# A perceiver block on one core: score maximum over two blocks, high parts exponentiated from shifted scores, biases laid out by the host, new orders

### Which function is being tuned?

```python
x = x + xattn(layernorm(x), ctx, Wq, bq, Wk, bk, Wv, bv)
#   q, k, v = q_in @ Wq + bq, ctx @ Wk + bk, ctx @ Wv + bv
#   softmax(q @ k.T / 16) @ v                        256 x 4096 scores
x = x + self_attn(layernorm(x), w_qkv, ln_w, w_proj)
#   rmsnorm on q and k, 16 heads, causal in windows of 64, softmax, @ w_proj
x = x + ffn(layernorm(x), ...)
#   x_attn = layernorm(x) @ attn_w + attn_b + x;  g = x_attn as (2, 8 experts, 16, 256)
#   h = gelu(g @ w1[e] + b1[e]);  y = h @ w2[e] + b2[e]     256 -> 1024 -> 256
#   gelu(y @ next_w + next_b)
```

### What was edited?

- The running maximum is kept over two blocks of 128 context rows, not four: the first chunk of a group compares its upper half with its lower half, later chunks are taken in two halves. The fold to one block is gone; TensorE transposes both blocks, and VectorE reduces over 256 columns per token tile.
- The high part of a probability is a second exponential of the shifted score, not a rounded copy of the first exponential; the first one, in place, now comes after it.
- The small operations of the shift are done per token tile with a scalar operand; the difference of the maxima has a semaphore of its own. The write of the mean column is split in two in the same way.
- The host repeats the bias rows of the value projection and of both expert layers to 128 partitions, so that the loads are plain.
- Which engine makes which low part, and the orders of all five engines, are new. `low_turned` goes from VectorE (1, 2, 3, 4, 7) and GpSimd (5, 6) to VectorE (1, 3) and GpSimd (2, 4, 5, 6, 7).

```diff
-        TURNED_LOW_POOL, ROWS_LOW_POOL = (5, 6), (1, 4, 7, 6, 5)
-        TURNED_LOW_DVE, ROWS_LOW_DVE = (1, 2, 3, 4, 7), (2, 3)
+        TURNED_LOW_POOL, ROWS_LOW_POOL = (2, 4, 5, 6, 7), (1, 2, 7, 5)
+        TURNED_LOW_DVE, ROWS_LOW_DVE = (1, 3), (3, 4, 6)
...
             def load_b1(g):
                 sp.wait_ge(pv_done, STEP_OF[GROUPS[0][-1], TT - 1] + 1)
-                sp.dma_start(b1_sb[:, g], b1[g * EG:(g + 1) * EG, :].unsqueeze(1).to_broadcast([EG, QUAD, DFF])
-                             ).then_inc(ld_b1, 16)
+                sp.dma_start(b1_sb[:, g], b1_rows[g]).then_inc(ld_b1, 16)
 
             def load_b2(g):
-                sp.dma_start(b2_sb[:, g], b2[g * EG:(g + 1) * EG, :].unsqueeze(1).to_broadcast([EG, QUAD, D])
-                             ).then_inc(ld_b2, 16)
+                sp.dma_start(b2_sb[:, g], b2_rows[g]).then_inc(ld_b2, 16)
...
             def turn_max(g):
-                pe.wait_ge(row_max_ready, g + 1)
+                pe.wait_ge(max_ready, MAXED[GROUPS[g][-1]])
...
                 for t in range(TT):
-                    last = transpose(turn_bank[:, t * P:(t + 1) * P], row_max[:, t * P:(t + 1) * P])
+                    for b in range(2):
+                        last = transpose(turn_bank[:, (2 * t + b) * P:(2 * t + b + 1) * P],
+                                         block_max[:, b, t * P:(t + 1) * P])
...
             def exps(n):
                 wait_less(act, n)
+                if STEPS[n][0]:
+                    wait_high(act, n)
                 A(sc_own(n), sc_own(n), ACT.Exp).then_inc(p_ready, 1)
...
             def high_p(n):
-                act.wait_ge(p_ready, n + 1)
+                wait_less(act, n)
                 if n >= P_RING:
                     act.wait_ge(pv_done, n - P_RING + 1)
-                A(pH[:, n % P_RING], sc_own(n), ACT.Copy).then_inc(high_act, 1)
+                A(pH[:, n % P_RING], sc_own(n), ACT.Exp).then_inc(high_act, 1)
...
             def max_scores(k):
...
-                before = sc_of(first) if k == first + 1 else block_max[:]
-                V.tensor_tensor(block_max[:], S_bank[k % 2], before, ALU.max).then_inc(max_ready, 1)
-
-            def fold_max(g):
-                dve.wait_ge(max_ready, MAXED[GROUPS[g][-1]])
-                if g:
-                    dve.wait_ge(turned_max, g)
-                V.tensor_reduce(row_max[:], block_max[:].rearrange("p b i -> p i b"), AX.X, ALU.max).then_inc(row_max_ready, 1)
+                        dve.wait_ge(turned_max, GROUP_OF[k])
+                    V.tensor_tensor(block_max[:], S[:, 0:2], sc_of(k)[:, 2:JB], ALU.max).then_inc(max_ready, 1)
+                    return
+                for h in range(2):
+                    dve.wait_ge(max_ready, MAXED[k] - 2 + h)
+                    V.tensor_tensor(block_max[:], S[:, 2 * h:2 * h + 2], block_max[:], ALU.max).then_inc(max_ready, 1)
...
-                chain(V.tensor_reduce(own_max[:], turn_bank[:, 0:TOK].rearrange("p (t j) -> p t j", t=TT), AX.X, ALU.max))
...
+                chain(V.tensor_reduce(own_max[:], turn_bank.rearrange("p (t j) -> p t j", t=TT), AX.X, ALU.max))
...
-                chain(V.tensor_scalar(w[:, :, D], w_mean[:, at:at + DC], 1.0 / D, None, ALU.mult))
+                for c in range(DC):
+                    chain(V.tensor_scalar(w[:, c, D:DX], w_mean[:, at + c:at + c + 1], 1.0 / D, None, ALU.mult))
...
+    laid["bv_rows"] = _np.repeat(given["L0_xattn_bv"][None, :], P, axis=0)
+    for n in ("b1", "b2"):
+        laid[f"{n}_rows"] = _np.repeat(given[f"L0_ffn_{n}"], QUAD, axis=0).reshape(2, P, -1)
```

```diff
             max_scores(7)
-            fold_max(1)
-            row_means(wproj_sb, DC, ld_wproj)
+            low_p(3)
+            low_rows(6)
             column_max(1)
...
             second(1, 0, 1)
             second(1, 1, 0)
+            turn_y(0)
             second(1, 1, 1)
             finish(0)
```

More of the change, by code:

```diff
@@ L17, in perceiver_block @@
 def perceiver_block(nc, x_rows, x_turned, ctx_rows, ctx_turned, wq_rows, wk_turned, vectors, weights, xbq,
-                    xbv, next_b, w1, b1, w2, b2, out):
-    D = xbv.shape[0]
+                    bv_rows, next_b, w1, b1_rows, w2, b2_rows, out):
+    D = bv_rows.shape[1]
     TOK = x_turned.shape[1] * P // D
@@ L32, in perceiver_block @@
     STEP_OF = {step: n for n, step in enumerate(STEPS)}
-    MAXED = [sum(1 for j in range(k + 1) if j not in (chunks[0] for chunks in GROUPS)) for k in range(NC)]
+    MAXED = [sum(1 if j in (chunks[0] for chunks in GROUPS) else 2 for j in range(k + 1)) for k in range(NC)]
     MAX_FIRST = (3, 7)
@@ L133, in perceiver_block @@
             pL = sbuf("pL", [P, P_RING, JB, P], F32R, early)
-            block_max = sbuf("block_max", [P, JB, TOK], F32, early)
-            row_max = sbuf("row_max", [P, TOK], F32, early)
+            block_max = sbuf("block_max", [P, 2, TOK], F32, early)
             diagonal = sbuf("diagonal", [P, TOK], F32, early)
@@ L232, in perceiver_block @@
             sem(n) for n in ("turned_low_dve", "turned_low_pool", "rows_low_dve", "rows_low_pool"))
-        s_done, sc_ready, max_ready, row_max_ready, turned_max, shift_ready, diagonal_ready, spread_done = (
-            sem(n) for n in ("s_done", "sc_ready", "max_ready", "row_max_ready", "turned_max", "shift_ready",
+        s_done, sc_ready, max_ready, fall_ready, turned_max, shift_ready, diagonal_ready, spread_done = (
+            sem(n) for n in ("s_done", "sc_ready", "max_ready", "fall_ready", "turned_max", "shift_ready",
                              "diagonal_ready", "spread_done"))
@@ L244, in perceiver_block @@
         LESS_POOL, HIGH_DVE, LOW_POOL = (), (), ()
-        LESS_DVE = (1, 0, 2, 7, 6, 3, 4, 5, 8, 9, 10, 12, 11, 13, 14, 15)
-        HIGH_ACT = (1, 2, 3, 5, 6, 7, 8, 9, 10, 11, 12, 13, 15, 14)
-        LOW_DVE = (2, 1, 3, 5, 6, 7, 8, 9, 10, 11, 12, 13, 14, 15)
-        TURNED_LOW_POOL, ROWS_LOW_POOL = (5, 6), (1, 4, 7, 6, 5)
-        TURNED_LOW_DVE, ROWS_LOW_DVE = (1, 2, 3, 4, 7), (2, 3)
+        LESS_DVE = (0, 6, 2, 1, 7, 5, 4, 3, 8, 9, 10, 13, 11, 12, 14, 15)
+        HIGH_ACT = (2, 1, 3, 5, 6, 7, 8, 9, 10, 11, 12, 13, 14, 15)
+        LOW_DVE = (1, 2, 3, 5, 6, 7, 8, 9, 10, 11, 12, 13, 14, 15)
+        TURNED_LOW_POOL, ROWS_LOW_POOL = (2, 4, 5, 6, 7), (1, 2, 7, 5)
+        TURNED_LOW_DVE, ROWS_LOW_DVE = (1, 3), (3, 4, 6)
         def wait_turned_low(engine, k):
@@ L377, in load_bv @@
             def load_bv():
-                sp.dma_start(bias_row[:], row(xbv).to_broadcast([P, D])).then_inc(ld_bv, 16)
+                sp.dma_start(bias_row[:], bv_rows).then_inc(ld_bv, 16)
             def load_next_b():
@@ L519, in _ @@
             x_rstd()
+            low_turned(2)
             low_rows(1)
+            low_rows(2)
+            low_turned(4)
             low_turned(5)
             low_turned(6)
-            low_rows(4)
+            low_turned(7)
             low_rows(7)
-            low_rows(6)
+            clear_v()
             low_rows(5)
-            clear_v()
             k_power(0)
@@ L899, in _ @@
             project_x(0)
+            turn_stats()
             turn_rstds()
-            turn_stats()
             project_x(1)
@@ L916, in _ @@
             scores_low(3)
-            attn_bias()
             scores_high(4)
             turn_max(0)
+            attn_bias()
             scores_low(4)
+            scores_high(5)
             spread_max(0)
-            scores_high(5)
             scores_low(5)
             scores_high(6)
+            scores_low(6)
             weigh(0, 0)
-            scores_low(6)
             weigh(0, 2)
+            scores_high(7)
             weigh(1, 0)
+            scores_low(7)
             weigh(1, 1)
-            scores_high(7)
-            scores_low(7)
             weigh(1, 2)
@@ L937, in _ @@
             weigh(3, 1)
+            turn_max(1)
             weigh(3, 2)
-            turn_max(1)
             weigh(4, 0)
@@ L942, in _ @@
             weigh(5, 0)
+            weigh(5, 1)
             spread_max(1)
-            weigh(5, 1)
             weigh(5, 2)
@@ L968, in _ @@
             weigh(13, 0)
+            xattn_out(0)
             weigh(13, 1)
-            xattn_out(0)
             weigh(13, 2)
             weigh(14, 0)
+            turn_x1(0)
             weigh(14, 1)
             weigh(14, 2)
-            turn_x1(0)
+            project_k(0)
+            project_q(0)
             weigh(15, 0)
             weigh(15, 1)
-            project_k(0)
             weigh(15, 2)
-            project_q(0)
+            project_v(0)
             turn_an(1)
-            project_v(0)
+            turn_k(0)
+            turn_rstd(0)
+            turn_q(0)
             xattn_out(1)
-            turn_k(0)
-            turn_q(0)
-            turn_rstd(0)
+            self_scores(0, 0)
             turn_x1(1)
-            self_scores(0, 0)
+            self_scores(0, 1)
             project_k(1)
             project_q(1)
-            self_scores(0, 1)
+            turn_a(0, 0)
+            turn_a(0, 1)
```

(202 more changed lines are left out.)

1 line of the change is left out of this document (removed).

### Where does the old version spend its time?

One profiled execution on the slowest core, in us unless ns is written; L12 is line 12 of the kernel. 1 busy time (PEld: TensorE's weight loads), 2 busy tenths in 40 slices (PEclk: granted clock), 3 DMA queues, 4 the chain that ended last, 5 costly groups with the idle time before them and its releaser, 6 DMA issues.

```text
span 130.4 us, 2423 instructions
## 1 busy us (share of the span) xinstructions
PE 112.3 (86%) x922; PEld 87.4 (67%) x922; DVE 81.9 (63%) x185; ACT 58.2 (45%) x102; POOL 24.8 (19%) x32
## 2 busy tenths in 40 slices
PE   6999999995699999499999989998899799008990
PEld 2357999993699998399999867876625345005550
DVE  2404897998599989999989269888544222002041
ACT  4035787977349946088952345454421100001011
POOL 6010051099000099400000131300102000000000
PEclk9999999999689999999999999999999999965797
DMA  2999999699510298603999989999999822210002
GB/s 87 373 387 404 343 304 377 245 400 329 206 59 0 38 327 317 287 5 65 398 413 421 369 222 200 217 240 230 265 421 413 359 111 111 101 49 0 0 0 80
DMA packets 8687, 29.90 MB, mean 229 GB/s; under 512 B 867, under 2 KB 2533, under 8 KB 7653
## 3 DMA queue, kind: packets, MB, share of 16 engines
q1 hardware_dynamic: 8388, 29.24, 65.5%
q10 hardware_dynamic: 288, 0.53, 1.1%
HBM read 29.50 MB, written 0.26 MB: 228 GB/s over the span
## 4 chain that ended last, share of the span: by engine, by line
PE 47%; SPq 21%; DVE 13%; DMA 12%; ACT 2%; issue 2%; DVEq 0%
SPq L333 16%; PE psum L691 13%; DMA b_sb<-in_L_ffn_b 12%; PE psum L546 4%; PE psum L874 4%; PE psum L620 3%; SPq L389 3%; PE psum L624 3%; DVE row_max L1371 3%; PE psum L642 3%; DVE block_max L1365 3%; PE psum L630 3%; PE psum L542 2%; SPq L330 2%; DVE wproj_sb L1438 2%
## 5 line engine op out<-in xcount | busy, mean ns | idle before, releaser
L620 PE MATMUL psum<-gH,t_hl 128*128 128x256 f32 x56 | 12.5, 307 | 0.0
L504 POOL TENSOR_TENSOR root<-base,neg_half 128x1 f32<-128x1 f32 (+1 forms) x8 | 4.6, 585 | 40.7 <-DVE base L1477 22.0
L624 PE MATMUL psum<-gL,t_hl 128*128 128x256 f32 x56 | 11.7, 292 | 0.0
L1168 ACT ACTIVATE wide_b<-psum 128x512 f32<-128x512 f32 x4 | 2.4, 597 | 20.1 <-PE psum L542 20.1
L481 POOL TENSOR_TENSOR c_last<-raw_ctx,c_last 128x1024 fp32r<-128x1024 f32 x4 | 8.7, 2200 | 13.0 <-ACT c_last L1060 13.0
L620 PEld LDWEIGHTS psum<-gH,t_hl 128*128 128x128 f32 x56 | 9.6, 206 | 0.2
L874 PE MATMUL psum<-w_slots,wide_b 128*32 128x256 f32 x128 | 9.3, 432 | 0.0
L624 PEld LDWEIGHTS psum<-gL,t_hl 128*128 128x128 f32 x56 | 9.3, 203 | 0.0
L1568 DVE TENSOR_TENSOR h<-psum,b_sb 128x256 f32<-128x256 f32 x2 | 0.8, 424 | 13.0 <-DMA b_sb<-in_L_ffn_b 7.6
L691 PE MATMUL psum<-c_last,pH 128*128 128x258 f32 (+1 forms) x64 | 9.0, 283 | 0.0
L853 PE MATMUL psum<-w_slots,xaT 128*32 128x512 f32 x64 | 7.9, 598 | 1.0 <-DMA w_slots<-in_L_ffn_w 1.0
(11 more groups left out here) (189 smaller groups left out, 259.2 us busy)
## 6 DMA issues: line engine op xcount, KB each, us to landing
w_slots<-in_L_ffn_w SPq DMA_DIRECT2D x16, 1024.0 KB, 12.4
raw_turned<-in_ctx_turned SPq DMA_DIRECT2D x7, 512.0 KB, 5.8
raw_ctx<-in_ctx_rows SPq DMA_DIRECT2D x7, 512.0 KB, 5.2
w_slots<-in_L_ffn_b SPq DMA_DIRECT2D x2, 512.0 KB
wqkv_sb<-in_weights SPq DMA_DIRECT2D x1, 768.0 KB, 5.9
t<-in_ctx_turned SPq DMA_DIRECT2D x1, 512.0 KB, 5.8
c<-in_ctx_rows SPq DMA_DIRECT2D x1, 512.0 KB, 8.2
wkT<-in_wk_turned ACTq DMA_DIRECT2D x1, 257.0 KB, 5.0
```

Source lines behind the costliest of these rows:

```text
L504: nc.gpsimd.tensor_tensor(root[:, t, lo:hi], base[:, t, lo:hi], neg_half[:, 0:hi - lo], ALU.pow).then_inc(done, 1)
L620: mm(S_bank[k % 2][:, b], tH[:, k % T_RING, c, b * P:(b + 1) * P], gH[:, c], start=(b % 2 == 0 and c == 0), stop=False, skip_group_check=True)
L624: mm(S_bank[k % 2][:, b], tH[:, k % T_RING, c, b * P:(b + 1) * P], gL[:, c], start=False, stop=False, skip_group_check=True)
```

### How fast was the old version?

| | before |
|---|---|
| time, median of 3 | 131.7 us (131.06 to 132.99) |
| the profiled execution | 132.11 us, span 130.4 us |
| TensorE matmul busy | 112.3 us (86%) |
| TensorE weight load busy | 87.4 us (67%) |
| VectorE busy | 81.9 us (63%) |
| ScalarE busy | 58.2 us (45%) |
| GpSimd busy | 24.8 us (19%) |
| DMA | 29.90 MB, mean 229 GB/s |
| chain that ended last, by engine | PE 47%, SP queue 21%, VectorE 13%, DMA 12% |

### What did the forecast say?

Bounds: a transfer at the end, the late-found shift in the middle. Wait 6.7, clock 1.5, late weights 1 and middle 3 sum to 12.2 us off 131.7, so 119.5 us, range 115.5 to 124.

### Did it help?

Change in run time: -10.6%.

The changed kernel took 117.0 us (median of 4 runs, 116.61 to 117.5), the kernel before 131.38 us (median of 4, 130.13 to 132.99). That is 14.4 us less. Executions of one kernel differ by a few per cent with the clock that they were granted, and the ratio of 0.894, with a 95% interval of 0.885 to 0.902, compares the quicker ones alone, without the 132.99 us. The profiled execution has a span of 115.5 us.

What follows compares the result with a forecast made beforehand.

Steps and rivals of the forecast that it cites:

- the end waits for a transfer: End of the kernel: TensorE's first transpose of the second layer's result waits 6.7 us for the second-layer bias tables.
- the transfers would then run at 414 GB/s and be done by about 97 us: Loads issued from about 60 us on, some 14.3 MB, shared by sixteen engines with full 128-partition rows; removes the 6.7 us wait.
- The terms of the end: Savings at the kernel's end: 6.7 us of wait, 1.5 us of clock, about 1 us of late weights.
- the one for late weights: Expert layers: about 1 us more saved on late weights.
- The clock's term: Last 13.1 us, after the wait, ran at clock 0.76; TensorE keeping its clock was estimated at 1.5 us.
- The term for the middle: Shift of each group found late, TensorE waiting 2.0 us twice for the diagonal; 3 us taken off.
- The two more transposes and the wider reduce: Chain to each group's shift: they give back about 1 us per group of what dropping the fold saves.
- the fullness of a later stretch: TensorE and VectorE nearly full between 62 and 72 us, the reason for taking only 3 us off the middle.
- GpSimd, slower at the low parts, could starve the scores: Strongest opposing case: scores starved by some 8 us, most of the tail's wait back, near 134 us; chance of slower 0.02.
- The high part by a second exponential: Probabilities in the middle: exponentiating twice costs ScalarE what the copy did and shortens the way to the high part.

### Why was the prediction right, and which term was too small?

The prediction was 119.5 us in a range of 115.5 to 124; measured were 117.0 us against 131.38 before.

**The main cause** is the loading of the two expert bias tables. With those loads alone changed, the kernel before took 122.48 us against 130.82 on the same chip: 8.3 of the 14.4 us. In the traces the stretch from the first expert matmul to the end of the second group's second layer takes 29.5 us before, 19.5 with the loads alone changed and 19.7 with the whole change, so the loads account for all that the expert layers gained. The rest of the gain is the work ahead of them. The fold is a large part of it: put back into the changed kernel it made it 120.95 us, 3.95 more. The new orders, the small operations, the sharing of the low parts and the plain load of the value projection's bias were not taken apart.

**That the end waits for a transfer** was right. TensorE waited 6.7 us for the sum with the second table, and the wait is gone after. The table came late because of the form of its load: four rows, each repeated 32 times, an outer size of four. In the last stretch of the kernel before, from 104 to 117.3 us, the DMA share was 0.24, which I take for about four engines of sixteen. Two runs separate the outer size from the repeated address: with four blocks of rows at their own addresses the changed kernel took 122.33 us, with the repeated rows in loads of 32 it took 117.26. A further level inside the load is not by itself what slows it: the weight loads of the second layer have one inside an outer size of 128, and the stretch in which they land holds 420 GB/s after. The page DMA: Bandwidth & Descriptors of the Trainium skill, in the section Why a DMA increments its semaphore by 16 and not by 1, says that a load is spread over the largest number of engines, up to 16, that divides the slowest dimension (of size above one) of both its sides. By that rule 4 against 128 gives four engines, and 32 against 32 gives sixteen; both runs agree, with a DMA share of 0.22 at the end for the first and no such stretch for the second.

**That the transfers would then run at 414 GB/s and be done by about 97 us** was right. With the loads alone changed they ran at 422 GB/s and were done by about 98 us. In the changed kernel they ran at 420 and were done near 93, in part because the work ahead let them start some 5 us earlier.

**The terms of the end**, 6.7 us of wait, 1.5 of clock and 1 of late weights, make 9.2. In the traces they make 10.0. Both waits are gone with the loads alone changed; the one for late weights is this row of the kernel before (TensorE waiting: total us, times, longest):

```profile
PE psum L853 <- DMA w_slots<-in_L_ffn_w: 1.0, 1, 1.0
```

The clock's term was 2.3 us and not 1.5: TensorE's own work in the stretch took 21.80 us before, at a granted clock of 0.88, and 19.52 us with the loads alone changed, at 1.00 (columns: us, then PE, PEld, DVE, ACT and POOL busy, clock, DMA share, GB/s; the first line is of the kernel before):

```profile
94.76:124.28 29.52, 21.80 (x222) 10.62 (x221) 6.22 (x16) 2.98 (x6) 0.70 (x1) 0.88 0.42 170
```

```profile
95.41:114.93 19.52, 19.52 (x222) 9.54 (x221) 6.22 (x16) 2.97 (x6) 0.70 (x1) 1.00 0.14 54
```

Most of that is the 64 matmuls of the second group's second layer, right after the wait, from TensorE's timelines of the same two runs:

```profile
119.24 5.04 PE L874 MATMUL psum<-w_slots,wide_b 128*32 128x256 f32 x64
```

```profile
111.27 3.66 PE L872 MATMUL psum<-w_slots,wide_b 128*32 128x256 f32 x64
```

**The term for the middle was the step that missed.** I took 3 us for it, arguing that the waits for the diagonal were 2.0 us twice and that TensorE and VectorE are nearly full between 62 and 72 us. By the medians it was 5.5 us, 122.48 with the loads alone changed less 117.0; by the stations in the traces 5.1 to 5.7, as the first expert matmul starts at 94.76 us before, at 95.41 with the loads alone changed and at 89.70 after. This holds for three of the four executions with the loads alone changed: the quickest one took 120.12 us at a mean granted clock of 0.993, and against it the rest of the change is worth 3.1 us. Two things were sized wrongly. The two more transposes and the wider reduce were to give back 1 us per group; the transposes take 0.60 us for 0.44 and the reduce 0.69 for 0.42, so about 0.4 us. And the fullness of a later stretch was the wrong row: the waits lie between 31 and 36 and between 50 and 56 us, and the first has a price of its own behind it, as the clock falls. Windows of the kernel before and of the changed one over the same times show it (columns as above):

```profile
31.00:36.00 5.00, 2.98 (x15) 2.59 (x14) 3.63 (x8) 2.10 (x3) 1.88 (x1) 0.73 0.72 252
...
50.00:56.00 6.00, 3.96 (x23) 3.25 (x22) 5.76 (x13) 1.26 (x4) 3.64 (x5) 1.00 0.68 261
```

```profile
31.00:36.00 5.00, 5.00 (x43) 4.95 (x42) 5.00 (x9) 3.67 (x5) 0.00 (x0) 1.00 0.61 197
...
50.00:56.00 6.00, 5.73 (x44) 5.36 (x45) 6.00 (x13) 3.87 (x9) 0.00 (x0) 1.00 0.27 82
```

Before, TensorE is idle for 2.0 us in each of the two windows, and in the first the granted clock is 0.73: part of it at 1.2 GHz, not 2.4, after the idle time. The same two matmuls, which spread the shift right behind each wait, show the difference (chain of waits before: start us, us, what):

```profile
33.67 1.22 PE psum L660 x2
...
55.18 0.70 PE psum L660 x2
```

After, one wait of 0.7 us for the diagonal is left, ending at 50.27 us, and both windows are at 1.00. I priced the clock at the end, but not here. How much of the 5.5 us it makes was not isolated; no trace shows where the clock stood in the execution of 120.12 us.

**That GpSimd, slower at the low parts, could starve the scores** did not come about. It makes five of the turned low parts at 2.4 to 2.8 us each, but TensorE shows no wait for them.

**The high part by a second exponential** was said to cost ScalarE what the copy did. That holds: 0.62 us each against 0.63 for the copy. With the copy put back the kernel took 117.54 us, 0.5 more.

### What carries over to other kernels?

Look at the outer dimension of every load: a broadcast of four rows to 128 partitions looks like one plain load in the program, but here such loads ran alone at 95 GB/s and a DMA share of 0.24, and the weights that were in flight with them fell to 233 GB/s from 414. Look for a stretch with a share near a quarter, and lay the rows out (117.0 us here), or issue one load per row (117.26). When a chain holds up a busy TensorE, count the stretch behind the wait as well, at the clock that it is granted there: here the same two matmuls took 1.22 us behind one wait and 0.70 behind another.

### What did the runs show of the hardware that I had not expected?

**A load with an outer size of four slows the others too.** While the first-layer tables and late weights were in flight, the DMA share stayed at 0.99 to 1.01 and the rate fell to 233 GB/s before, 231 with the tables broadcast in the changed kernel and 216 with distinct rows in four blocks, against 420 to 422 with plain loads. The issuing engine also spends 20.8 us on the last four weight loads before and 4.1 after. The packets themselves take longer: between 76 and 86 us of the kernel before, one of 8192 bytes took 0.62 us in the median, and 0.31 in the same stretch with the tables laid out. Why was not settled.

**Some VectorE operations end only when GpSimd's running one does.** Before, an addition of two 128x2 tiles took 1.71 us, where the same form takes 0.16 us elsewhere. Its end, 32.90 us, is that of the GpSimd operation beside it, 32.88:

```profile
31.19 1.71 DVE L1377 TENSOR_TENSOR top<-own_max,qbk_sb 128x2 f32<-128x2 f32 x1
```

```profile
30.70 2.18 POOL L481 TENSOR_TENSOR c_last<-raw_ctx,c_last 128x1024 fp32r<-128x1024 f32 x1
```

In the same way the column write of 2.27 us ended at 53.36 us, and a GpSimd clear at 53.33. In the changed kernel the first group's addition is done per token tile with a scalar operand and takes 0.47 us for both tiles at 29.85 us, while a GpSimd operation runs. The second group's form, with two tile inputs and a scalar, is held up still: it takes 1.69 us from 47.43 on, beside a GpSimd operation that ends at 48.85. The page SBUF — State Buffer of the Trainium skill, in the section Who interferes with whom, says that VectorE and GpSimd share a port pair, an exclusive lock, and that a VectorE instruction with two SBUF inputs contends with a GpSimd instruction that reads SBUF, not with one that only writes it. The 1.71 us of the addition of two tiles, beside a GpSimd subtraction that reads SBUF, agree. The column write has one input and ran beside a clear, so it is no such case. No run here isolates the cause of either.
